# A shared input product of seven half-block products in place of eight, in a one-core graph and mixture-of-experts layer

### Which function is being tuned?

```python
def _swiglu(x):
    a, b = jnp.split(x, 2, axis=-1)
    return jax.nn.silu(a) * b
...
h_shared = _swiglu(flat @ shared_in_w.T)
out_shared = h_shared @ shared_out_w.T + shared_out_b
...
h_expert = _swiglu(flat @ expert_in_w.T)
...
for e in range(E):
    routed = routed + comb[:, e:e + 1] * (h_expert @ expert_out_weight[e].T)
return (out_shared + routed).reshape(Bx, Tx, Cx)
```

### What was edited?

The shared input product is laid out as blocks of two by two: contraction rows in two halves (two chunks of 128 each), the rows of a group in two halves, and silu columns against factor columns. Seven products of half blocks (Strassen's scheme in its form with shared sums) take the place of eight. Each set has now seven products of six matmuls, with 250 columns (125 in the last group). The four weight sums (units 8 to 11) and four row differences per group are formed by GpSimd in fp32 and then split into fp16 halves by ScalarE and VectorE; a part of them is scheduled inside the hidden-row stage for the experts. The seven products go to three PSUM banks a set, and VectorE adds up what the blocks share from SBUF copies. Two sets are interleaved. Four expert units are split in halves and partly later, and the transposes of the counts come before tile 9.

```diff
+NSET = 2 * J // 2 * len(GROUPS)
+PAIRW = 4
+BLKS = 7
...
+        def tsum(g):
+            return spare(10240, 8 * halfw(g)).rearrange("p (i c n) -> p i c n", i=4, c=2)
...
+        def wblk(q, c):
+            return W[:, 4 * q:4 * q + 4, :, :].rearrange("p k s n -> p (k s n)")[:, 2 * BLKS * 512 * c:2 * BLKS * 512 * (c + 1)].rearrange(
+                "p (s n) -> p s n", s=2)
+
+        setof = [(q, g, j) for q in range(2) for g in range(len(GROUPS)) for j in range(4 * q, 4 * q + 4)]
+        sbanks = [[ps[b] for b in bs] for bs in ((4, 5, 6), (0, 1, 2))]
+
+        def part(n, k):
+            w2 = halfw(setof[n][1])
+            o = (0, 250, 1024, 1274)[k] + 512 * (n % 2)
+            return mscr[:, o:o + w2]
+
+        def prod(n):
+            w2 = halfw(setof[n][1])
+            o = 1024 + 500 * (n % 2)
+            return gcat[:, o:o + 2 * w2]
...
+            def weight_sums(z):
+                u = U_SIN + z
+                lo1, hi1, hi2, lo2 = (stg[:, u % NSTG, 512 * k:512 * (k + 1)] for k in range(4))
+                s1, s2, s3, s4 = (ssum[z][:, 512 * k:512 * (k + 1)] for k in range(4))
+                pool.wait_ge(stg_in[u % NSTG], 16 * (u // NSTG + 1))
+                if z == 0:
+                    pool.wait_ge(S["at_mm"], TILES)
+                elif z == 1:
+                    pool.wait_ge(S["gn_mm"], TILES)
+                else:
+                    pool.wait_ge(S["w_rdy"], u - 1)
+                    pool.wait_ge(hr_st[0], 16 * (TILES // 2))
+                    pool.wait_ge(hr_st[1], 16 * (TILES // 2))
+                g.tensor_tensor(s3, lo1, lo2, ALU.subtract)
+                link(g.tensor_tensor(s1, lo2, hi2, ALU.add))
+                link(g.tensor_tensor(s2, s1, lo1, ALU.subtract))
+                g.tensor_tensor(s4, hi1, s2, ALU.subtract).then_inc(S["ws_sum"], 1)
+
+            def row_sums(k, first):
+                t0, w2 = GROUPS[k][0], halfw(k)
+                f, l = slice(t0 * P, t0 * P + w2), slice(t0 * P + w2, t0 * P + 2 * w2)
+                lo, hi = slice(0, 2), slice(2, 4)
+                d = tsum(k)
+                if first:
+                    pool.wait_ge(S["yT_rdy"], 3 * C)
+                    pool.wait_ge(S["gn_mm"], TILES)
+                    if k:
+                        pool.wait_ge(S["xd_rdy"], k)
+                    g.tensor_tensor(d[:, 0], xT[:, 0, lo, l], xT[:, 0, lo, f], ALU.subtract)
+                    link(g.tensor_tensor(d[:, 2], xT[:, 0, hi, l], xT[:, 0, lo, l], ALU.subtract))
+                    g.tensor_tensor(d[:, 0], d[:, 0], xT[:, 1, lo, l], ALU.add)
+                    link(g.tensor_tensor(d[:, 2], d[:, 2], xT[:, 1, hi, l], ALU.add))
+                    g.tensor_tensor(d[:, 0], d[:, 0], xT[:, 1, lo, f], ALU.subtract)
+                    link(g.tensor_tensor(d[:, 2], d[:, 2], xT[:, 1, lo, l], ALU.subtract))
+                else:
+                    link(g.tensor_tensor(d[:, 1], xT[:, 0, hi, l], d[:, 0], ALU.subtract))
+                    link(g.tensor_tensor(d[:, 1], d[:, 1], xT[:, 1, hi, l], ALU.add))
+                    link(g.tensor_tensor(d[:, 3], xT[:, 0, hi, f], d[:, 1], ALU.subtract))
+                    g.tensor_tensor(d[:, 3], d[:, 3], xT[:, 1, hi, f], ALU.add).then_inc(S["xd_sum"], 1)
+
+            weight_sums(0)
             for t in range(TILES):
                 for u in range(2):
                     n = 2 * t + u
@@ -370,6 +464,10 @@
                                     hrow[t % 2][:, 512 * u:512 * (u + 1)], ALU.subtract).then_inc(S["eh_l"], 1)
                 pool.wait_ge(S["eh_l"], 2 * t + 2)
                 g.dma_start(h_rows[t * P:(t + 1) * P, :], hrow[t % 2]).then_inc(hr_st[t % 2], 16)
+                if t == 2:
+                    weight_sums(1)
+                if 3 <= t <= 8:
+                    row_sums((t - 3) // 2, t % 2 == 1)
...
-            n = 0
-            for t0, nt in GROUPS:
-                c0, w = t0 * P, nt * P
-                for j in range(J):
-                    pool.wait_ge(S["h_h"], n + 1)
-                    g.tensor_tensor(hT[:, 1, j, c0:c0 + w], mscr[:, 1024 + 512 * (n % 2):1024 + 512 * (n % 2) + w],
-                                    hT[:, 0, j, c0:c0 + w], ALU.subtract).then_inc(S["h_rdy"], 1)
-                    for m in (2 * n, 2 * n + 1) if n < TILES else ():
-                        k, t = m % TOPK, m // TOPK
-                        g.indirect_dma_start(tok_of, bass.IndirectOffsetOnAxis(ap=sloti[:, 1, k, t:t + 1], axis=0),
-                                             tokid[:, t:t + 1], None).then_inc(S["tok_put"], 16)
-                    if n == TILES + 1:
-                        pool.wait_ge(S["tok_put"], 16 * TOPK * TILES)
-                        g.dma_start(tokidx[:, :], tok_of.rearrange("(p i) o -> p (i o)", p=128)).then_inc(S["tok_ld"], 16)
-                    if n == TILES + 2:
-                        pool.wait_ge(S["tok_ld"], 16)
-                        for z in range(2):
-                            pool.wait_ge(hr_st[z], 16 * (TILES // 2))
-                        gather(0)
-                        gather(1)
-                    n += 1
+            pool.wait_ge(S["xd_rdy"], len(GROUPS))
+            pool.wait_ge(S["w_rdy"], U_SIN + 2)
+            puts = [(k, t) for t in range(TILES) for k in range(TOPK)]
+
+            def put_slots(m):
+                for k, t in puts[m:m + 2]:
+                    g.indirect_dma_start(tok_of, bass.IndirectOffsetOnAxis(ap=sloti[:, 1, k, t:t + 1], axis=0),
+                                         tokid[:, t:t + 1], None).then_inc(S["tok_put"], 16)
+
+            for n in range(NSET):
+                q, k, j = setof[n]
+                t0, w = GROUPS[k][0], GROUPS[k][1] * P
+                if n in (0, 2):
+                    weight_sums(2 + n // 2)
+                if n < TILES:
+                    put_slots(2 * n)
+                pool.wait_ge(S["h_h"], n + 1)
+                g.tensor_tensor(hT[:, 1, j, t0 * P:t0 * P + w], prod(n), hT[:, 0, j, t0 * P:t0 * P + w], ALU.subtract).then_inc(S["h_rdy"], 1)
+                if n == NSET // 2 + 1:
+                    pool.wait_ge(S["tok_put"], 16 * TOPK * TILES)
+                    g.dma_start(tokidx[:, :], tok_of.rearrange("(p i) o -> p (i o)", p=128)).then_inc(S["tok_ld"], 16)
+                if n == NSET // 2 + 6:
+                    pool.wait_ge(S["tok_ld"], 16)
+                    for z in range(2):
+                        pool.wait_ge(hr_st[z], 16 * (TILES // 2))
+                    pool.wait_ge(S["sz_mm"], NSET + NSET // 3)
+                    gather(0)
+                    gather(1)
...
+            def seven_high(z, k):
+                u = U_SIN + z
+                to = wblk(z // 2, z % 2)[:, 0]
+                if k == 0:
+                    act.wait_ge(stg_in[u % NSTG], 16 * (u // NSTG + 1))
+                    act.wait_ge(S[unit_needs(u)[0]], unit_needs(u)[1])
+                    s.activation(to[:, 0:1536], stg[:, u % NSTG, 0:1536], ACT.Copy, scale=WS)
+                else:
+                    act.wait_ge(S["ws_sum"], z + 1)
+                    o = 1024 * (k - 1)
+                    ins = s.activation(to[:, 1536 + o:2560 + o], ssum[z][:, o:o + 1024], ACT.Copy, scale=WS)
+                    if k == 2:
+                        ins.then_inc(S["w_h"], 1)
+
+            def xdiff_high(k, z):
+                act.wait_ge(S["xd_sum"], k + 1)
+                if z == 0:
+                    act.wait_ge(S["yT_mm"], 3 * C)
+                w2 = halfw(k)
+                s.activation(xdiffs(k, 2 * z, 0), tsum(k)[:, 2 * z:2 * z + 2].rearrange("p i c n -> p i (c n)"), ACT.Copy).then_inc(S["xd_h"], 1)
...
             hid_e(3, (1,))
-            unit(U_SIN)
+            for k in range(3):
+                seven_high(0, k)
             hid_e(4)
             act.wait_ge(S["gt_req"], 1)
             s.activation(gt[:, 1], gt[:, 0], ACT.Exp).then_inc(S["gt_exp"], 1)
-            for t in range(5, TILES):
-                hid_e(t)
-                if t in (5, 6, 7):
-                    unit(U_SIN + t - 4)
-            for z in range(2):
-                act.wait_ge(hr_st[z], 16 * (TILES // 2))
-            n = 0
-            act.wait_ge(S["eh_l"], 2 * TILES)
-            for t0, nt in GROUPS:
-                w = nt * P
-                for j in range(J):
-                    act.wait_ge(S["h_mm"], n + 1)
-                    if n >= 2:
-                        act.wait_ge(S["h_f"], n - 1)
-                    s.activation(mscr[:, 512 * (n % 2):512 * (n % 2) + w], ps[2 * (n % 2)][:, 0:w], ACT.Silu,
-                                 scale=1 / WS).then_inc(S["h_silu"], 1)
-                    act.wait_ge(S["h_f"], n + 1)
-                    s.activation(hT[:, 0, j, t0 * P:t0 * P + w], mscr[:, 1024 + 512 * (n % 2):1024 + 512 * (n % 2) + w],
-                                 ACT.Copy).then_inc(S["h_h"], 1)
-                    n += 1
-                    if n in EXP_AT:
-                        unit(U_EXP + EXP_AT.index(n))
-                    if n == 21:
```

(298 more changed lines are left out.)

38 lines of the change are left out of this document (27 added, 11 removed).

### What does the profiler show before the change?

The page is one execution under the profiler, slowest core; times in us unless marked ns, Lnnn a source line. Parts: engine busy times, 40 slices in busy tenths (PEclk is TensorE's granted clock), DMA queues, the critical chain, the costliest instruction groups (busy, mean ns, idle before and its releaser), DMA issues.

```text
span 723.8 us, 12090 instructions
## 1 busy us (share of the span) xinstructions
PE 702.0 (97%) x4382; PEld 434.3 (60%) x4382; DVE 386.8 (53%) x735; ACT 262.1 (36%) x386; POOL 172.3 (24%) x170
## 2 busy tenths in 40 slices
PE   6979999999999999999999999999899999999998
PEld 6646677775676556665766544447655555555554
DVE  5886678966577577865345512222336532531164
ACT  3853233325732322365344223333435352622000
POOL 4250000000070000023223257732222112212462
PEclk9999999999999999999999999999999999999999
DMA  9200003000121330012234212231176847744674
GB/s 247 107 1 1 1 2 117 2 8 8 63 84 60 110 123 1 0 30 58 88 115 125 84 23 59 60 118 59 59 247 212 314 170 246 247 131 140 204 210 150
DMA packets 24416, 73.90 MB, mean 102 GB/s; under 512 B 7058, under 2 KB 7404, under 8 KB 20273
## 3 DMA queue, kind: packets, MB, share of 16 engines
q1 hardware_dynamic: 8607, 39.74, 16.2%
q0 software_dynamic: 10768, 25.52, 12.1%
q10 hardware_dynamic: 4994, 8.01, 3.0%
HBM read 57.90 MB, written 15.31 MB: 101 GB/s over the span
## 4 chain that ended last, share of the span: by engine, by line
PE 86%; DVE 7%; ACT 3%; issue 2%; DMA 1%; POOL 0%; SPq 0%; DVEq 0%; POOLq 0%
PE banks L1356 66%; PE banks L1405 7%; PE banks L1716 4%; PE banks L1393 3%; PE banks L1587 1%; PE banks L1379 1%; DVE st L771 1%; DMA x<-in_x 1%; PE banks L1596 1%; PE banks L1420 1%; ACT big L616 1%; PE banks L1386 1%; PE banks L1559 1%; DVE x L1137 1%; PE banks L1761 0%
## 5 line engine op out<-in xcount | busy, mean ns | idle before, releaser
L1356 PE MATMUL banks<-W,xT 128*125 128x512 f16 (+1 forms) x1392 | 315.1, 381 | 4.4 <-ACT big L472 2.0
L1356 PEld LDWEIGHTS banks<-W,xT 128*125 128x125 f16 (+2 forms) x1392 | 165.4, 121 | 128.0 <-issue 8.0
L1356 PE MATMUL banks<-xT,W 128*128 128x500 f16 (+1 forms) x720 | 128.1, 339 | 0.4 <-DVE xn L1163 0.4
L1356 PEld LDWEIGHTS banks<-xT,W 128*128 128x128 f16 x720 | 69.9, 97 | 56.5 <-issue 0.7
L748 DVE SCALAR_TENSOR_TENSOR W<-stg,W 128x2048 f16<-128x2048 f32 x30 | 68.5, 2304 | 47.6 <-ACT W L438 47.6
L1356 PE MATMUL banks<-W,big 128*125 128x512 f16 x360 | 81.5, 381 | 0.0
L1356 PEld LDWEIGHTS banks<-W,big 128*125 128x125 f16 x360 | 48.4, 137 | 29.2 <-issue 2.3
L369 POOL TENSOR_TENSOR big<-xn,big 125x512 f16<-125x512 f32 x20 | 23.5, 1173 | 170.4 <-ACT big L631 170.4
L380 POOL DMA_INDIRECT xn<-h_rows,tokidx x29 | 34.1, 1175 | 124.5 <-PE banks L1716 108.6
L1326 DVE CAST xT<-banks 128x1024 f32 x22 | 26.9, 1223 | 61.0 <-PE banks L1716 61.0
L438 ACT ACTIVATE W<-stg 128x2048 f16<-128x2048 f32 x30 | 56.3, 1902 | 0.0
(11 more groups left out here) (324 smaller groups left out, 786.9 us busy)
## 6 DMA issues: line engine op xcount, KB each, us to landing
stg<-in_units SPq DMA_DIRECT2D x30, 1024.0 KB, 5.2
y_rows<-xT ACTq DMA_DIRECT2D x29, 256.0 KB, 5.5
h_rows<-big POOLq DMA_DIRECT2D x10, 500.0 KB, 3.6
out_x<-x SPq DMA_DIRECT2D x10, 224.0 KB
stg<-in_wqkT SPq DMA_DIRECT2D x2, 1024.0 KB, 11.1
x<-in_x SPq DMA_DIRECT2D x2, 896.0 KB
xn<-h_rows,tokidx POOLq DMA_INDIRECT x29, 5.6
x<-in_x SPq DMA_DIRECT2D x1, 448.0 KB
```

Of the source, the lines that this page charges most:

```text
L1356: ins = te.matmul(dst, lhs(sl, c), rhs(sr, c), start=(first and c == 0 and k == 0), stop=(last and c == n - 1 and k == 2))
```

### What were the times without the change?

| what | value |
|---|---|
| time, median of 3 runs | 724.67 us (723.69 to 727.03) |
| profiled execution's span | 723.8 us |
| granted TensorE clock, mean | 1.000 of full speed |
| PE (TensorE matmul) busy | 702.0 us, 97% |
| DVE (VectorE) busy | 386.8 us, 53% |
| ACT (ScalarE) busy | 262.1 us, 36% |
| POOL (GpSimd) busy | 172.3 us, 24% |
| PE's share of the chain that ended last | 86% |

### What did the forecast say?

The prediction took TensorE to bound the changed stage and summed 724.7 - 5 (gain) + 5 + 8 + 3 + 7 (stops and added work) = 743 us. It predicted 742 us, range 728 to 753.

### Did it help?

Change in run time: +5.2%.

The changed kernel took 763.9 us (761.44 to 766.2) against 725.85 us (723.69 to 727.11): 1.052 times as long, with an interval of 1.049 to 1.055. The profiled executions span 761.8 and 723.8 us, 38.0 us apart. PE is busy for 703.4 us against 702.0 us, so nearly all of the difference is time in which TensorE stands still, although it has an eighth less to do in the stage that was changed.

A forecast was written before the change was run, and what follows sets the result against it.

The forecast's parts named there:

- The split of unit 9 ahead of the top-k operations: Ahead of the top-k operations: 3,584 columns of split for unit 9 instead of 2,048 cost some 3 us more.
- GpSimd's wait for VectorE ahead of the second group's sums: Group 1, after tile 6: row sums wait for VectorE's previous differences, the next low half queues behind; TensorE stops 5 us.
- The one behind the routing chain: Group 2: VectorE first runs the routing chain, so tile 9's gated products come late and set 1 waits about 8 us.
- The weight sums and scatters: Product stage, first pairs: GpSimd forms two weight sums and issues scatters before freeing the double-buffered gated product; 7 us.
- The gain: Shared input product: seven half-block products take 97.5 us against 101.70 us, a gain of only some 5 us.
- The 125-column matmul: Shared input product: 336 matmuls of 125 columns, priced by the 128-column turn at 75 ns, make 25 us.
- The other side: GpSimd's sums fit its idle time, TensorE never stops: about 718 us; faster by over 0.5% was given 0.10.

The follow-up runs named there:

- the mended order: Changed kernel with all sums and scatters, an own buffer for the second group's differences, unit 9's split and VectorE's low halves later, unit 15's earlier: 753.75 us.

### Why was the prediction wrong: slower as forecast, but 38 us where 17 were forecast?

**The main cause.** GpSimd, which had idle time before, was put on the path of TensorE. With its sums left out (those of three of the four weight units, and all row sums) the kernel took 746.3 us in place of 763.9, and with the scatters left out too 738.1 us: 25.8 of the 38 us. The scatters were there before at no cost; they came to cost 8.2 us once the narrow sets had become shorter (2.4 us) than GpSimd's work on one (3.6 to 4.1 us). Part of that cost is on VectorE: its operations lasted longer while GpSimd worked beside them, one gated product 4.51 in place of 0.42 us. The rest is order: with that work still left out, moving the split of a weight unit, the low halves of row differences and GpSimd's wait for them gave 6.4 us more (731.7), and VectorE's split of one expert weight unit put back ahead of the experts' chunks another 4.5 us (727.2 us, against 725.7 before).

**What was right.** The stops of TensorE were named in the right places, and their sizes came out almost to the digit. The split of unit 9 ahead of the top-k operations was put at 3 us and is a wait of 2.90 us. GpSimd's wait for VectorE ahead of the second group's sums was put at 5 us and is 4.89 us. The one behind the routing chain was put at 8 us and is 8.15 us. The weight sums and scatters were put at 7 us over the first pairs and are waits of 2.76, 2.64 and 1.62 us, 7.0 together. The runs bear out three of the four causes. With a buffer of their own for the second group's differences the 8.15 us fell to 3.88, and with VectorE's low halves of the differences moved behind the first pair and GpSimd's wait for them taken out (sums and scatters left out too) to 0.78. With the sums left out the 4.89 us went and 2.9 us stayed, and these went once the split of unit 9 was moved behind tile 7. The own buffer alone did not free the hidden-row stage: the 2.90 and 4.89 us came back as one wait of 6.62 us, since the sums then fell beside the split of unit 9 and both lasted longer.

**What was right by luck.** The 7 us of the first pairs came out in size and not by the road that was given. GpSimd was to free the gated product too late, but VectorE waited for that only three times, 7.4 us together, and none of these waits is in the first pairs. There its own operations lasted longer beside GpSimd's: a split of 1536 columns 2.93 in place of 1.76 us, a gated product 4.51 in place of 0.42 us. With GpSimd's sums left out the waits in these places are 0.36 us, none and 0.54 us. The 3 us for unit 9 were put down to 1,536 more columns; VectorE's split took 4.0 us in place of 2.3, and it also started later, for it waited 3.96 in place of 2.50 us for ScalarE's high halves.

**Where it failed: the sum stopped at these four waits.** They are 23 us, and the measured waits in these places are 23.0. Three terms are missing.

- *The clock behind the stops.* After the wait of 8.15 us TensorE ran at 0.50 of its clock, 1.2 GHz, for the 4 us from 432, and at a mean of 0.81 in the next four; after that of 4.89 us 48 matmuls took 12.58 in place of 10.57 us. It was at 0.50 again from 464 to 468. In the product stage PE is busy for 98.7 us, where the same matmuls at their undisturbed rates take 90.7 us (672 at 107 ns, 336 at 56 ns). By an estimate from the granted clock and PE's busy time in stretches of 4 us, 5 to 6 of these 8 us are the half clock and the rest the ends of matmul chains that nothing follows at once, as in the kernel whose stage ran at the full clock (sums and scatters left out, order mended) PE is busy for 92.5 us. With the 2.0 us ahead of it that is some 10 us that were not in the sum, 7 to 8 of them the clock's. The Trainium skill, "TensorE: Matmul & The Clock Gate", section "Wait — 56ns, not 53.3ns?", has the start-to-start time of matmuls as the columns over 1.2 GHz when cold and over 2.4 GHz plus about 2.5 ns when warm. An estimate by that rule is 107 ns for 250 columns and 55 ns for 125 when warm, and 208 ns for 250 when cold; the trace agrees with 107 and 56 ns, and with 207 ns behind the wait (18 matmuls from 432.49 to 436.22).
- *The waits in the rest of the product stage.* Beyond the first pairs there are 10.6 us in eleven waits of 0.3 to 2.4 us, the four longest before narrow sets or right behind them. There a set is 42 x 56 ns = 2.4 us on TensorE, while GpSimd needs 3.6 to 4.1 us for two scatters and a low half, and each set still has its seven steps on VectorE and four on ScalarE. The longest wait in the first half's narrow sets is 2.44 us; it was still 2.45 us with the sums left out, and 0.87 us with the scatters left out too. The prediction had priced the narrow sets in TensorE's time alone.
- *The stage behind.* From the last product to the end it is 4.2 us longer (213.7 against 209.5 us). Expert unit 15 is split later, so unit 17 loads later, and TensorE waits 1.93 us for VectorE's copy of a turned chunk; two groups of 24 matmuls there take 6.43 and 6.58 in place of 5.34 us. With VectorE's split put back ahead (in the kernel without the sums and scatters) the time fell by 4.5 us, only part of which the trace ties to that wait. The move of these units stood in the change and the prediction gave it no term.

In the profiled executions the 38.0 us are 10.9 us by which the product stage starts later, 22.8 us by which it is longer (25.8 us of waits and 8.0 us of clock and chain ends, less the 11.0 us that the scheme saves), and the 4.2 us behind it.

**The gain was mis-sized, in the other direction.** The 125-column matmul was priced at 75 ns, from a group of 384 in 28.9 us. Those come in 24 batches of 16. A batch counts as 1.06 us busy while the matmuls of other work behind it start 0.90 us after it does, that is 56 ns for one, and some of the batches count as up to 2.14 us. Back to back, 36 narrow matmuls take 2.0 us here, 56 ns each. The scheme so takes 11.0 us off TensorE (101.7 less 90.7), not 5. (Its own terms made it 4.2, 101.7 less 97.5.) Had this been right alone, the forecast would have been further off.

**The other side** (GpSimd's sums fit in its idle time, TensorE never stops, 718 us) is refuted twice: the sums cost 17.6 us, and even with the sums (but for one unit's) and scatters left out and the order mended the kernel took 727.2 us.

**Where the 11 us of the scheme went.** In this last kernel the product stage lasts 101.5 us, as before, at the full clock: 90.7 us of matmuls, 9.0 us of waits for ScalarE's and VectorE's steps, and the ends of chains. So the seven-product scheme, with most of its sums for nothing, came out even in this pipeline; the loss in the measured kernel is what feeds it. Some 2.3 us of those 9.0 us belong to the order chosen for this kernel, which moved VectorE's low halves of the differences into the second pair's way (2.7 us of waits there, 0.37 us without the move).

**What stays open.** How much of the 25.8 us on GpSimd is the amount of its work, with the operations of VectorE that last longer beside it, and how much its place: with all sums in the mended order the kernel took 753.8 us, but there GpSimd began two weight sums later than it had to. Where all of the 4.5 us of the moved expert unit came from is open too. A version in which both the sums and the order are free of waits was not run.

### What carries over to other kernels?

An engine with much idle time is not free to take work, if it makes a step of the pipeline in order: ask what will stand behind the new work in its queue and what a wait inside the new work can hold up. Price a scheme that saves TensorE a share of its columns per set against the other engines' time per set, for the smallest set too, since that time shrinks less. Reckon that operations of VectorE which read two operands from SBUF last longer beside GpSimd's. And once a stop of several microseconds is forecast, add the half clock behind it, here 2 us after a wait of 4.9 us and 1.9 us after one of 2.84 us in the experts' stage (24 matmuls in 7.24 in place of 5.34 us), but nothing after one of 2.90 us in the hidden-row stage.

### What did the runs show of the hardware that had not been expected?

GpSimd and VectorE held each other up where both worked from SBUF. In the kernel in which the second group's row sums fell beside VectorE's split of a weight unit, two operations of 128 x 1024 took 4.10 us, against 2.35 us with no sum beside them, and three sums of 128 x 500 took 2.47, 2.05 and 2.00 us, against 1.06 to 1.14 us in another order. In the changed kernel four top-k products of 125 x 40 numbers took as long as four of GpSimd's sums (timeline of VectorE, then the first and last of the sums beside them):

```profile
392.05 4.21 DVE L1451 TENSOR_TENSOR gcat<-gcat 125x40 f32<-125x40 f32 x4
```

```profile
391.85 1.09 POOL L448 TENSOR_TENSOR big<-big,xT 128x500 f32<-128x500 f32 x1
...
395.13 1.07 POOL L451 TENSOR_TENSOR big<-big,xT 128x500 f32<-128x500 f32 x1
```

Before, the same four products took 0.90 us. One small operation passed for each large one of GpSimd's. The gated product of 128 x 250 that took 4.51 in place of 0.42 us stood beside three of GpSimd's operations that followed each other without a gap. The Trainium skill, "SBUF — State Buffer", section "SBUF: two separate sides", says that VectorE and GpSimd share a port pair under an exclusive lock, which a VectorE operation with two inputs from SBUF also needs when GpSimd's operation reads SBUF, and that the other blocks for the whole instruction. By that rule the small products wait for one sum each, and the trace agrees with 4.21 us for the four beside four sums of 1.07 to 1.13 us.
